# Attention pipeline of a conditioned transformer block: value products and full-size products placed in separate slots

### What is the reference?

```
# x: (16, 256, 256), t: (16, 64), 16 heads of 16 features, hidden size 1024
x = x + a_alpha * _attention(_ada_rmsnorm(x, t, attn_gamma_w, attn_beta_w), W_q, W_k, W_v, W_o)
x = x + f_alpha * _swiglu(_ada_rmsnorm(x, t, ffn_gamma_w, ffn_beta_w), gate_w, hidden_w, out_w, out_b)
mean = jnp.mean(x, axis=-1, keepdims=True)
var = jnp.mean(jnp.square(x - mean), axis=-1, keepdims=True)
out = (x - mean) * jax.lax.rsqrt(var + EPS) * weight + bias
out = (out + tanh(t @ lin_w.T + lin_b)[:, None, :]) * weight + bias

# _attention
q, k, v = split(x @ W_q.T), split(x @ W_k.T), split(x @ W_v.T)
attn = softmax(scale * einsum('bnqd,bnkd->bnqk', q, k))
return einsum('bnqk,bnkd->bnqd', attn, v).transpose(0, 2, 1, 3).reshape(b, l, dm) @ W_o.T
```

### What does the change do?

Value products 0, 1 and 2 move from slots 2, 4 and 6 to slots 3, 5 and 7, and product 3 from slot 0 of the next step to its slot 1. The full-size work goes to even slots: the V product from slot 1 to 0, the transposed tokens from 0 to 2, the transposed values from 3 to 2, the transposed attention output and second query half from 5 to 4, the second key half and output projection from 7 to 6. On ScalarE, the V copy moves from slot 2 to 1 and the normalization from slot 1 to 2. The wait for split maxima moves from ScalarE's copies to TensorE's value products. VectorE splits the maxima before the residual product. SyncE issues the scratch writes one step later in its program, right behind the maxima of half 1 instead of behind those of half 0.

```diff
@@ SyncE, step: moved here (behind load_maxima(1, i, p)) from behind load_maxima(0, i + 1, q) @@
+                if has(i + 2):
+
+                    if has(i):
+                        for half in range(HALVES):
+                            wait_dma(sp, qk_in[half], i, p, GATHERS)
+                            apart(sp)
+                    spread(0, qn, q_split, q_out, i + 2, p)
+                    spread(1, kn, k_split, k_out, i + 2, p)
...
@@ ScalarE @@
-            def copy_pv(grp, b, par, split, n):
-
-                wait(act, split, n)
+            def copy_pv(grp, b, par):
+
                 wait(act, pv_ready[grp], b + 1)
                 sc.activation(pv_sb[:, par, grp, :], acc, ACT.Copy).then_inc(pv_done[grp], 1)
...
                     if u == 1:
                         if has(i - 1):
-
-                            copy_pv(NG - 1, i - 1, q, m_split[1], i + 1 if has(i) else i)
-                        if has_norm(i + 3):
-                            normed(g_b, 2 if isinstance(i, int) and i + 3 >= B else 0, norm_batch(i + 3), i + 3)
-                    if u == 2 and has(i + 1):
-                        wait(act, v_ready, i + 2)
...
+                            copy_pv(NG - 1, i - 1, q)
+                        if has(i + 1):
+                            wait(act, v_ready, i + 2)
...
+                            sc.activation(v[q][:, :, :, 0:DH], g_a[:].rearrange("p (t h d) -> p t h d", t=TT, h=HEADS),
+                                          ACT.Copy).then_inc(v_done, 1)
+                    if u == 2 and has_norm(i + 3):
+                        normed(g_b, 2 if isinstance(i, int) and i + 3 >= B else 0, norm_batch(i + 3), i + 3)
...
                     if u == 7:
                         if has(i):
-                            copy_pv(2, i, p, m_split[0], i + 2 if has(i + 1) else i + 1)
+                            copy_pv(2, i, p)
...
@@ VectorE, step @@
-                    if u == 4 and has(i - 1):
+                    if u == 3 and has(i - 1):
                         divide(0, g_c, i)
...
                     if u == 0:
+                        if has(i):
+                            split_maxima(1, i)
                         if has(i - 2):
                             add_up(i - 2, p)
-                        if has(i):
-                            split_maxima(1, i)
-                    if u == 4:
-                        if has(i - 1):
-                            divide(1, g_a, i)
-                        if has(i + 1):
-                            split_maxima(0, i + 1)
+                    if u == 3 and has(i - 1):
+                        divide(1, g_a, i)
+                    if u == 4 and has(i + 1):
+                        split_maxima(0, i + 1)
...
@@ TensorE, dense @@
                 if u == 0:
                     if has(i):
 
-                        if not has(i - 1):
+                        if has(i - 1):
+                            wait(pe, pv_done[NG - 2], i)
+                        else:
                             wait(pe, m_split[0], i + 1)
                         transposed_maxima(1, i)
+                    if has(i + 1):
+                        if has(i + 2):
+                            wait(pe, k_split, i + 3)
...
+                        by_tokens(g_a, lambda l, k: xn[:, q, l, k, :], 2, 0)
+                        by_tokens(g_a, lambda l, k: xn[:, q, l, k, :], 2, 1).then_inc(v_ready, 1)
+                if u == 2:
...
-                if u == 5:
                     if has(i - 1):
...
-                if u == 7:
+                if u == 6:
...
@@ TensorE, step @@
-                    if u == 0 and has(i - 1):
+                    if u == 1 and has(i - 1):
+                        if has(i):
+                            wait(pe, m_split[1], i + 1)
                         weighted_values(NG - 1, i - 1, 1 - p)
-                    if u in (2, 4, 6) and has(i):
+                    if u in (3, 5, 7) and has(i):
+                        if u == 5 and has(i + 1):
+                            wait(pe, m_split[0], i + 2)
                         weighted_values(u // 2 - 1, i, p)
                     dense(u, i, p)
```

More of the change, by code:

```diff
@@ L331, in step @@
                     load_maxima(0, i + 1, q)
-                if has(i + 3):
-                    if has(i + 1):
[L335 to L339, removed]
                 if isinstance(i, int) and i == -1:
@@ L523, in step @@
                         if has(i - 1):
-                            copy_pv(NG - 1, i - 1, q, m_split[1], i + 1 if has(i) else i)
-                        if has_norm(i + 3):
-                            normed(g_b, 2 if isinstance(i, int) and i + 3 >= B else 0, norm_batch(i + 3), i + 3)
-                    if u == 2 and has(i + 1):
-                        wait(act, v_ready, i + 2)
[L530 to L533, removed]
+                            copy_pv(NG - 1, i - 1, q)
+                        if has(i + 1):
+                            wait(act, v_ready, i + 2)
+                            if isinstance(i, int) and i == -1:
+                                act.wait_ge(v_ones, 2)
+                            sc.activation(v[q][:, :, :, 0:DH], g_a[:].rearrange("p (t h d) -> p t h d", t=TT, h=HEADS),
+                                          ACT.Copy).then_inc(v_done, 1)
+                    if u == 2 and has_norm(i + 3):
+                        normed(g_b, 2 if isinstance(i, int) and i + 3 >= B else 0, norm_batch(i + 3), i + 3)
                     if u == 3 and has(i):
-                        copy_pv(0, i, p, m_split[1], i + 1)
+                        copy_pv(0, i, p)
                     if u == 4:
@@ L545, in step @@
                         if has(i):
-                            copy_pv(1, i, p, m_split[0], i + 2 if has(i + 1) else i + 1)
+                            copy_pv(1, i, p)
                         if has(i - 1):
@@ L837, in dense @@
                     if has(i):
-                        if not has(i - 1):
+                        if has(i - 1):
+                            wait(pe, pv_done[NG - 2], i)
+                        else:
                             wait(pe, m_split[0], i + 1)
                         transposed_maxima(1, i)
+                    if has(i + 1):
+                        if has(i + 2):
+                            wait(pe, k_split, i + 3)
+                        else:
+                            wait(pe, o_done[1], i - 1)
+                        if isinstance(i, int) and i == -1:
+                            pe.wait_ge(attn_lo, 4)
+                        by_tokens(g_a, lambda l, k: xn[:, q, l, k, :], 2, 0)
+                        by_tokens(g_a, lambda l, k: xn[:, q, l, k, :], 2, 1).then_inc(v_ready, 1)
+                if u == 2:
                     if has_norm(i + 3):
@@ L849, in dense @@
                         transposed_tokens(g_b, xt_ready)
[L850 to L869, removed]
+                    if has(i - 1):
+                        wait(pe, pv_done[NG - 1], i)
+                        if has(i - 2):
+                            wait(pe, y_scaled, i)
+                        transposed_values(0, g_c, i, q)
+                        if has(i + 1):
+                            wait(pe, v_done, i + 2)
+                        elif has(i - 2):
+                            wait(pe, o_done[1], i - 1)
+                        transposed_values(1, g_a, i, q)
                 if u == 4:
@@ L891, in dense @@
                         by_features(g_b, 0, q, 1).then_inc(q_ready, 1)
[L892 to L898, removed]
-                if u == 7:
-                    if has(i + 3):
+                if u == 6:
+                    if has(i + 3):
+                        if not has(i - 1):
+                            if has(i + 1):
+                                wait(pe, v_done, i + 2)
+                            elif has(i + 2):
+                                wait(pe, k_split, i + 3)
+                        by_features(g_a, 1, q, 0)
                         by_features(g_a, 1, q, 1).then_inc(k_ready, 1)
```

### Where does the old version spend its time?

How to read it: one execution, slowest core, us unless ns; L and a number is a source line. 1 busy time by engine, 2 the same in 40 slices (tenths; PEclk the granted TensorE clock), 3 DMA queues, 4 the chain that set the end, 5 groups by cost and what they waited for, 6 DMA issues and landing times.

```text
span 639.9 us, 14806 instructions
## 1 busy us (share of the span) xinstructions
PE 590.7 (92%) x5494; PEld 510.1 (80%) x5494; DVE 436.3 (68%) x775; ACT 334.7 (52%) x720; POOL 299.3 (47%) x371
## 2 busy tenths in 40 slices
PE   4677899999999998999998899999999999999994
PEld 4565677777777666777666799999999999999993
DVE  7465677777778676777772356766676777667664
ACT  2315666776676666676665244444444444444431
POOL 7222133432443342343220256777666666776653
PEclk9768989999999999999999899999999999999998
DMA  6927566677676668576602001111111100111110
GB/s 160 293 86 220 162 208 191 191 215 230 179 218 206 175 191 235 167 213 189 145 13 68 1 2 43 43 41 41 41 41 41 35 22 25 41 41 41 42 42 34
DMA packets 40556, 73.12 MB, mean 114 GB/s; under 512 B 5544, under 2 KB 18472, under 8 KB 40520
## 3 DMA queue, kind: packets, MB, share of 16 engines
q1 hardware_dynamic: 40520, 72.64, 39.0%
HBM read 42.60 MB, written 29.43 MB: 113 GB/s over the span
## 4 chain that ended last, share of the span: by engine, by line
PE 69%; SPq 10%; DMA 7%; DVE 4%; issue 4%; ACT 3%; POOL 1%; DVEq 0%; POOLq 0%; ACTq 0%
PE g L780 17%; PE mx L780 14%; PE st L780 14%; PE pv L780 7%; DMA qs<-nmt 7%; PE pv L996 5%; PE st L980 5%; SPq L277 4%; SPq L292 4%; PE mx L940 3%; DVE kn L663 1%; ACT kn L564 1%; DVE neg_max L650 1%; PE g L809 1%; PE g L888 1%
## 5 line engine op out<-in xcount | busy, mean ns | idle before, releaser
L650 DVE TENSOR_REDUCE neg_max<-mx 128x4 f32<-128x1024 f32 x128 | 156.6, 1223 | 68.4 <-PE mx L940 68.1
L508 ACT ACTIVATE prob<-st 128x1024 f32<-128x1024 f32 x128 | 131.2, 1025 | 98.0 <-PE st L980 94.6
L442 POOL TENSOR_TENSOR qs<-prob,qs 128x256 fp32r<-128x256 f32 x128 | 101.4, 793 | 81.5 <-ACT qs L580 79.7
L780 PE MATMUL st<-xn,w_ffn 128*128 128x256 f32 x768 | 100.9, 281 | 0.0
L780 PE MATMUL mx<-xn,w_ffn 128*128 128x256 f32 x768 | 100.6, 281 | 0.0
L780 PEld LDWEIGHTS mx<-xn,w_ffn 128*128 128x128 f32 x768 | 94.6, 190 | 0.4 <-issue 0.4
L780 PEld LDWEIGHTS st<-xn,w_ffn 128*128 128x128 f32 x768 | 93.8, 188 | 0.0
L980 PE MATMUL st<-qs,ks 64*128 64x256 f32 x512 | 65.1, 333 | 17.5 <-DMA qs<-nmt 14.8
L780 PE MATMUL g<-xn,w_attn 128*128 128x256 f32 x384 | 67.1, 320 | 6.7 <-POOL xn L390 6.7
L980 PEld LDWEIGHTS st<-qs,ks 64*128 64x128 f32 x512 | 38.6, 186 | 42.9 <-DMA qs<-nmt 18.2
L780 PE MATMUL pv<-w_ffn,qs 128*128 128x256 f32 x384 | 66.0, 280 | 4.0 <-POOL qs L442 3.9
(11 more groups left out here) (86 smaller groups left out, 867.3 us busy)
## 6 DMA issues: line engine op xcount, KB each, us to landing
qs<-qk_scratch SPq DMA_DIRECT2D x64, 192.0 KB, 4.2
ks<-qk_scratch SPq DMA_DIRECT2D x64, 192.0 KB, 5.0
qk_scratch<-qn SPq DMA_DIRECT2D x16, 512.0 KB, 2.8
qk_scratch<-kn SPq DMA_DIRECT2D x16, 512.0 KB, 2.8
crow<-cond_rows SPq DMA_DIRECT2D x16, 384.0 KB, 3.6
x_sb<-in_x SPq DMA_DIRECT2D x16, 256.0 KB, 3.9
qk_scratch<-qn SPq DMA_DIRECT2D x16, 256.0 KB, 3.0
qk_scratch<-kn SPq DMA_DIRECT2D x16, 256.0 KB, 3.5
```

Of the source, the lines that this page charges most:

```text
L442: gp.tensor_tensor(h_lo[:, j, :], h_full[:, j, :], plain(h_hi[:, j, :]), ALU.subtract).then_inc(hl_done[j], 1)
L508: sc.activation(prob[:, k:k + 2, :, :].rearrange("p k t q -> p (k t q)"), st[:].rearrange("p e n -> p (e n)"), ACT.Exp, scale=SCALE).then_ ...
L650: ve.reduce_max(neg_max[:, u // HS, :, u % HS, :], mx[:].rearrange("p e (t k) -> p e t k", t=TT), AX.X, negate=True).then_inc(max_done[u], 1)
L780: op = te.matmul(out, lhs(l, k), rhs(r, k), start=start and k == 0 and n == 0, stop=stop and k == tiles - 1 and n == 2)
```

### How long did it take before?

| what | value |
|---|---|
| median of three runs | 644.56 us |
| profiled execution | 641.76 us |
| its span | 639.9 us |
| TensorE matmul (PE) busy | 590.7 us, 92% |
| VectorE (DVE) busy | 436.3 us, 68% |
| ScalarE (ACT) busy | 334.7 us, 52% |
| GpSimd (POOL) busy | 299.3 us, 47% |
| granted TensorE clock, 160 to 320 us | 1.00 |
| largest shares of the chain that ended last | PE 69%, SyncE's DMA queue 10%, DMA 7% |

### What happened to the run time?

New time over old: 1.0058, so slower.

The changed kernel took 647.84 us, the median of 20 runs (640.38 to 654.35), against 644.14 us for the kernel before over 20 runs (639.16 to 649.59). The ratio is 1.0058, 95% interval 1.0031 to 1.0085. In a second comparison it was 648.20 against 644.00 us, ratio 1.0079 (1.0035 to 1.0123). The ratios leave out the executions over 1.5% above the fastest of their kernel, so they differ a little from the ratios of the medians.

What follows compares the result with a forecast made beforehand. The prediction took TensorE to bound the attention stage; minus 0.8, plus 1.1, plus about 0.2 made 0.4 to 0.5 us a step, 6 us over some 14 steps. It forecast 650 us, with 8 chances in 10 for 637 to 661.

Steps and rivals of the forecast that it cites:

- The DMA wait goes, minus 0.8 us a step: TensorE's wait ahead of slot 4 for the maxima DMA, some 0.8 us a step, was to go, partly lost to later sending.
- sent half a microsecond later: On VectorE the reduction and maxima split stand behind the keys' low part, so maxima go out about half a microsecond later.
- The keys' split comes late, plus 1.1 us a step: In slot 0 the V product waits for the keys' bank, split only after value product 2: about 1.1 us a step.
- The normalized input comes 0.4 us late for slot 4, plus 0.2 us a step: ScalarE's V copy and normalization crowd exponentials 2 and 3, delaying slot 4's input about 0.4 us: another 0.2 to 0.7 us.
- 0.4 to 0.5 us longer a step, over 14 steps, 6 us: Attention-stage sum: minus 0.8, plus 1.1, plus about 0.2 us a step; some 14 steps make 6 us, feed-forward stage untouched.
- the three outcomes named: Whole kernel: faster by over 1%, chance 0.20; within 1%, 0.34; slower by over 1%, 0.46.
- slower by over 1%: Outcome for the whole kernel: time more than 1% longer than the kernel before, given chance 0.46.

### Why the forecast held, and which of its terms did not

- **The main cause.** The change adds no work. It makes the steady steps of the attention stage longer (19.00 to 19.82 us) because the row maxima of half 0, the first four of a step's eight slots, land too late for slot 0. SyncE's new order puts the scratch writes (1.5 MB) just ahead of the loads of alpha, x and weights (0.64 MB) and of the half 0 gathers, all behind the half 1 maxima. In a typical step the DMA engines are 0.06 busy while the half 1 maxima are issued and 0.98 busy when the half 0 maxima are. The last row of maxima landed up to 8.0 us after its issue, 2.7 to 4.3 us in the kernel before, and an x load after 5.9 us instead of 3.9. With only those three loads issued ahead of the half 1 maxima, the kernel took 640.21 us where the change took 648.20, and no steady step waited for maxima, though the half 0 maxima were issued at the same distance from the half 1 maxima (9.77 and 9.88 us). The Trainium skill, page "DMA: Bandwidth & Descriptors", section "Issuing engines are not separate DMA queues", says that transfers run on the same 16 DMA engines and interleave, whichever engine issued them. The trace agrees as far as the small maxima rows landed late while bulk transfers kept those engines busy (7.97 us in the worst step, at a DMA share of 0.85).

- **Neither half of the change is better alone.** The new slots with SyncE's old order took 663.51 us, SyncE's new order with the old slots 656.43 us, both beside a kernel before of 641.95 us. So the 0.6% is what is left of two losses that partly cancel: the new order keeps the late key write out of the way of the half 1 maxima, and makes the half 0 maxima late.

- **"The DMA wait goes, minus 0.8 us a step": this step failed.** The forecast credited the change with the wait ahead of slot 4 and asked only how far the later split of the half 1 maxima would eat into it. That wait did go, but the same data for the other half became late: 11.5 us of waiting ahead of slot 0 in eleven steps, against 8.6 us ahead of slot 4 before, so plus 0.3 us a step in place of minus 0.8. The old slots with SyncE's new order alone took 656.43 us and waited there in the same way, so the new order is enough to cause it. The forecast had not followed SyncE's queue past the half 1 maxima. Nor were these sent half a microsecond later: they were issued 3.56 us behind the start of slot 0 in a step of the kernel before and 3.00 us in one of the kernel after.

- **"The keys' split comes late, plus 1.1 us a step": right in mechanism and size, wrong in how often it counts.** Value product 2 moved behind the key product, ScalarE copies it first, and the V product then waits for the keys' bank. Where nothing hides it, slot 0 takes 3.35 us instead of 2.29, so the wait costs 1.06 us. But it lies directly behind the wait for the half 0 maxima, and the splitting goes on during that wait: in the changed kernel it lengthened slot 0 in four of the eleven steps, by 0.4 to 1.0 us, some 2.5 us in all and 0.2 us a step. Splitting the keys early and nothing else left the steps at 19.77 us and the kernel at 650.86 us, no gain. With SyncE's old order as well it took 639.54 us, against 663.51 us with the keys late (all three beside a kernel before of 641.95 us). So removing the late keys gains nothing beside the crowded transfers, and much where the key write stands ahead of the maxima that slot 4 needs.

- **"The normalized input comes 0.4 us late for slot 4, plus 0.2 us a step": did not happen.** The eleven steps show no wait of TensorE for it, and slot 4 took 3.03 to 3.06 us in all of them.

- **"0.4 to 0.5 us longer a step, over 14 steps, 6 us": near the total with much luck.** The steady steps were longer by 0.82 us and not 0.4 to 0.5: about 0.3 of maxima, 0.2 of keys, 0.15 of key gathers that landed late and 0.15 of lower clock. That is 9.1 us in eleven; the end was longer by 2.3 us. The filling of the pipeline was shorter by 7.2 us: batch 2 began at 83.84 us instead of 91.04. With the old slots and the new order of SyncE it began at 83.69, so that gain is the order's; the kernel before had waited 3.68 and 1.70 us for the half 1 maxima there. Minus 7.2 plus 9.1 plus 2.3 is the measured 4.2 us between the profiled spans. The direction and the range held; that 650 lay within 3 us of 647.84 is owed to these terms cancelling. The likeliest of the three outcomes named, slower by over 1%, did not come.

- **Half clock, a term that the forecast had not.** Of the 17.7 us by which slots 7 and 0 of the eleven steps exceed those without waits (1.72 and 2.29 us), 11.7 lie in slot 7, nearly all the wait for the maxima ahead of the next step's slot 0, and 6.0 in slot 0. Of the latter 1.7 us is no wait: behind the 5.15 us wait the granted clock was 0.50 for 4.1 us and the V product took 2.91 us instead of 1.68.

### What carries over to other kernels?

A transfer that one slot waits for is late by what is queued around it, so moving bulk writes away from one small, urgent transfer has to be followed through the whole period of the issuing queue, up to the next urgent one. Ask of every stretch how busy the DMA engines are: a stretch at 0.06 beside one at 0.98 is room for the loads that nobody waits for. When two waits stand one behind the other, removing the second alone can show nothing (650.86 us with the keys split early, 639.54 us with the first wait reduced as well), and its price has to be measured with the first gone.

### What did the runs show of the hardware that was not expected?

- Landing times depend on the crowd: with the same bytes, an x load took 3.9 us in the kernel before, 5.9 us in the one after and 4.2 us with the loads issued in the idle stretch.

- A wait of TensorE may cost more than itself. The stretch behind the 5.15 us wait, granted clock third from the end:

```profile
126.30:130.40 4.10, 4.03 (x21) 3.58 (x21) 2.37 (x4) 1.02 (x1) 0.22 (x2) 0.50 0.01 5
```

  That is the lower of the two levels, 1.2 GHz; it was reached during the wait (0.92 from 122 to 124 us, 0.50 from 124 us on). In another profile of the changed kernel a wait of 1.78 us was followed by a granted clock of 0.58 over the next 3.6 us, and with the slots changed and SyncE's order put back a wait of 1.69 us was followed by a slot of 4.27 us instead of 2.72, at a clock of 0.60. In the kernel before, a wait of 1.79 us was followed by a slot of the usual 2.57 us. The length of the wait alone does not tell which.
